# Attention plus routed experts on eight cores: x tiles asked for earlier, a transpose ahead, finer last pieces, and one block's row sums moved ahead of its neighbour's maxima

**Profiler page.** How to read it: one execution, slowest core, us unless ns; L and a number is a source line. 1 busy time by engine, 2 the same in 40 slices (tenths; PEclk the granted TensorE clock), 3 DMA queues, 4 the chain that set the end, 5 groups by cost and what they waited for, 6 DMA issues and landing times.

```text
span 1356.8 us, 24530 instructions; the slowest of 8 cores (1352.3 to 1356.9 us)
## 1 busy us (share of the span) xinstructions
PE 1322.0 (97%) x8612; PEld 819.1 (60%) x8750; DVE 879.6 (65%) x1378; ACT 572.7 (42%) x767; POOL 437.2 (32%) x395
## 2 busy tenths in 40 slices
PE   6999999999999999999999999999999999999997
PEld 2455444467666666666666666666666666666653
DVE  3798688767787887878878643645454444545363
ACT  4666243434443444444443243434343343434342
POOL 1011000002543545435452424333432433333431
PEclk9999999999999999999999999999999999999999
DMA  9998668852487767677562244474646465663546
GB/s 213 282 258 182 165 194 222 250 186 79 109 158 169 136 138 169 122 183 127 140 142 36 74 75 100 98 146 80 138 73 139 79 141 86 124 133 63 79 66 129
DMA packets 59051, 185.99 MB, mean 137 GB/s; under 512 B 15569, under 2 KB 15953, under 8 KB 56338
## 3 DMA queue, kind: packets, MB, share of 16 engines
q0 software_dynamic: 28768, 86.29, 39.0%
q1 hardware_dynamic: 25984, 83.40, 18.8%
q10 hardware_dynamic: 4178, 14.72, 3.1%
HBM read 202.70 MB, written 87.29 MB: 214 GB/s over the span
## 4 chain that ended last, share of the span: by engine, by line
PE 91%; DMA 3%; DVE 2%; issue 1%; ACT 1%; DVEq 1%; ACTq 0%; POOL 0%; SPq 0%; POOLq 0%
PE pS L1260 30%; PE pO L1277 30%; PE pE L1328 9%; PE pO L1241 5%; PE pO L1159 4%; PE pS L1241 3%; PE pS L1159 2%; PE pO L1217 2%; PE pO L1260 1%; PE pE L1320 1%; DMA Wv<-wvT 1%; DMA xin<-x 1%; DMA fin<-out 1%; PE pS L1217 1%; PE pE L1150 1%
## 5 line engine op out<-in xcount | busy, mean ns | idle before, releaser
L1277 PE MATMUL pO<-V,ring 128*128 128x512 bf16 x1917 | 462.0, 379 | 8.3 <-ACT stag L1096 2.5
L1260 PE MATMUL pS<-Qb,xnT 128*128 128x256 bf16 x3840 | 458.3, 273 | 0.2 <-DVE run L701 0.2
L1260 PEld LDWEIGHTS pS<-Qb,xnT 128*128 128x128 bf16 x3840 | 374.9, 98 | 90.5 <-issue 0.4
L701 DVE TENSOR_TENSOR run<-run,pS 128x512 f32<-128x512 f32 x225 | 154.7, 688 | 321.8 <-ACT ring L1115 314.3
L1115 ACT COPY ring<-pS 128x512 f32<-128x512 f32 x240 | 140.4, 585 | 461.7 <-PE pS L1260 430.6
L1277 PEld LDWEIGHTS pO<-V,ring 128*128 128x128 bf16 x2016 | 195.6, 98 | 198.9 <-issue 6.5
L623 DVE SCALAR_TENSOR_TENSOR dump<-px,nmean,G 128x1024 uint8<-128x1024 f32 x192 | 252.6, 1316 | 26.0 <-DMA px<-x 6.4
L775 DVE TENSOR_TENSOR ring<-ring,pM 128x1024 f32<-128x1024 f32 x128 | 155.3, 1215 | 2.5 <-issue 2.4
L515 POOL DMA_INDIRECT We<-s_W,widx x78 | 86.2, 1105 | 214.4 <-PE pE L1328 144.3
L1127 ACT ACTIVATE ring<-ring,cst_s 128x1024 bf16<-128x1024 f32 x128 | 147.5, 1153 | 2.7 <-DVE ring L775 2.7
L1328 PE MATMUL pE<-We,xgT 128*128 128x512 bf16 x604 | 143.1, 379 | 1.1
(11 more groups left out here) (159 smaller groups left out, 1001.5 us busy)
## 6 DMA issues: line engine op xcount, KB each, us to landing
px<-x SPq DMA_DIRECT2D x64, 512.0 KB, 5.6
xin<-x SPq DMA_DIRECT2D x32, 512.0 KB, 6.5
s_W<-ewp POOLq DMA_DIRECT2D x32, 512.0 KB, 8.8
out<-px SPq DMA_DIRECT2D x32, 512.0 KB, 6.8
out<-stag POOLq DMA_DIRECT2D x30, 512.0 KB, 7.1
s_xnb<-xnb SPq DMA_DIRECT2D x32, 256.0 KB, 5.5
s_Q<-Qst ACTq DMA_DIRECT2D x14, 512.0 KB, 7.3
Qb<-s_Q ACTq DMA_DIRECT2D x14, 512.0 KB, 4.0
```

Source lines behind the costliest of these rows:

```text
L701: v.tensor_tensor(rn, rn, ps, op=Alu.max).then_inc(v_max, 1)
L1260: mm = t.matmul(out, xnT4[:, 2 * k + kt, dc, :], rows[:, dc, :], start=(dc == 0), stop=(dc == 7))
L1277: mm = t.matmul(pO[q][:, h * 512:(h + 1) * 512], ptile(c, kt, q), V3[:, 2 * k + kt, h * 512:(h + 1) * 512], start=(k + kt == 0), stop=(k = ...
```

**Old kernel.**

| what | value |
|---|---|
| measured time, 3 runs | 1358.1 to 1359.52 us, median 1359.03 us |
| profiled execution | 1358.46 us, span of its slowest core 1356.8 us |
| TensorE matmul busy | 1322.0 us, 97% of the span |
| VectorE / ScalarE / GpSimd busy | 879.6 / 572.7 / 437.2 us |
| granted TensorE clock, by core | 0.998 to 1.0 |
| chain that ended last | PE 91%, DMA 3%, DVE 2%, issue 1%, ACT 1% |
| exponential of a 128x1024 tile (L1127) | 1153 ns each |
| last P V matmuls (L1289) end; four final multiply-adds (L945) | 1350.64 us; 1348.75 to 1351.49 us |

**Reference program.**

```python
xn = _layernorm(x)                                   # x: (8, 4096, 1024) f32
Q, K, V = xn @ Wq.T + bq, xn @ Wk.T + bk, xn @ Wv.T + bv
attn = softmax((Q @ K.T) * 1024 ** -0.5)
chosen = argmax(xn @ gate_w.T)                       # one of 8 experts for each token
expert_out = xn @ expert_w[chosen].T
out = x + attn @ V + (xn + expert_out)
```

**Modification.** Tiles 6 and 7 of x get statistics of their own in place of a common pair (`GROUPS`), and the statistics of tile 5 come behind the first V tile. The fifth x tile is asked for behind Wv chunk 1 and the sixth behind chunk 4, in place of 4 and 6. `turn(1)` stands ahead of the first product with Wv, and the transposes and products of the first three tiles are put in another order on TensorE and ScalarE. The row sums of block 14 are computed at step 236 ahead of the maxima of block 15, in place of step 238. The two last reads have a semaphore each, and the last 512 columns are finished and stored as two pieces of 256.

```diff
-GROUPS = [(i,) for i in range(6)] + [(i, i + 1) for i in range(6, NT, 2)]
-STAT_AFTER = {1: 5, 2: 6, 3: 7, 5: 8}
-STAT_AFTER.update({i: i // 2 + 6 for i in range(6, NT - 6, 2)})
+GROUPS = [(i,) for i in range(8)] + [(i, i + 1) for i in range(8, NT, 2)]
+STAT_AFTER = {0: (5,), 2: (6,), 3: (7,), 4: (8,), 5: (9,)}
+STAT_AFTER.update({i: (i // 2 + 7,) for i in range(6, NT - 6, 2)})
+PIECES = ((0, 0, 512), (0, 512, 512), (1, 0, 512), (1, 512, 256), (1, 768, 256))
...
             for i in range(4):
                 load_x(i)
-            sy.wait_ge(ld_wv[4], 16)
-            load_x(4)
+            for i, k in ((4, 1), (5, 4)):
+                sy.wait_ge(ld_wv[k], 16)
+                load_x(i)
             sy.wait_ge(ld_wv[6], 16)
             store_xn(0)
-            load_x(5)
...
-                if k >= 6:
-                    load_wqk(k - 6)
-                if k >= 16:
-                    if k == 16:
+                if k >= 7:
+                    load_wqk(k - 7)
+                if k >= 17:
+                    if k == 17:
                         g.wait_ge(v_gx, 1)
-                    load_wqk(k - 3)
+                    load_wqk(k - 4)
...
             for c in range(-LEAD, LAST + 1):
-                if c % 16 == 14 and 0 <= c < NP:
+                if c == NP - 20:
+                    row_sums(NB - 1)
+                if c % 16 == 14 and 0 <= c < NP and c != NP - 18:
                     row_sums(c // 16 + 1)
...
-            v.wait_ge(ld_fin, 32)
-            for n in range(4):
-                q, h = divmod(n, 2)
-                v.wait_ge(t_fin, max(n, 1))
-                if n == 0:
-                    v.wait_ge(v_l, NB)
+            v.wait_ge(v_l, NB)
+            for n, (q, o, w) in enumerate(PIECES):
+                v.wait_ge(t_fin, (1, 1, 2, 3, 3)[n])
+                v.wait_ge(ld_fin[q], 16)
...
             small(0)
             norm(0)
+            small(1)
+            norm(1)
+            keep(0)
+            keep(1)
             a.wait_ge(t_bv, 1)
             a.copy(bvb[:], pS[:]).then_inc(a_bv, 1)
-            keep(0)
-            small(1)
-            norm(1)
             small(2)
-            keep(1)
             norm(2)
+            keep(2)
             small(3)
-            keep(2)
             norm(3)
             keep(3)
             small(4)
...
                 if i == 6:
+                    small(7)
                     norm(7)
                 if i >= 6 and i % 2 == 0 and i + 2 < NT:
-                    small(i // 2 + 4)
+                    small(i // 2 + 5)
...
             turn(0)
-            t.wait_ge(a_xnT, 1)
-            for dc in range(3):
-                t.wait_ge(ld_wv[dc], 16)
-                vmm(0, dc)
             turn(1)
+            for i in range(2):
+                t.wait_ge(a_xnT, i + 1)
+                for dc in range(3):
+                    if i == 0:
+                        t.wait_ge(ld_wv[dc], 16)
+                    vmm(i, dc)
             t.wait_ge(ld_wv[3], 16)
-            vmm(0, 3)
-            t.wait_ge(a_xnT, 2)
-            for dc in range(4):
-                if dc == 2:
-                    turn(2)
-                vmm(1, dc)
+            for i in range(2):
+                vmm(i, 3)
+            turn(2)
             t.wait_ge(ld_wv[4], 16)
             for i in range(2):
                 vmm(i, 4)
             t.wait_ge(a_xnT, 3)
             t.wait_ge(a_bv, 1)
             for dc in range(5):
-                if dc == 3:
-                    turn(3)
                 vmm(2, dc)
             for dc in range(5, 8):
                 t.wait_ge(ld_wv[dc], 16)
...
+                if dc == 6:
+                    turn(3)
```

More of the change, by code:

```diff
@@ L294, in build_nc @@
         st_out = sem("st_out")
-        ld_fin = sem("ld_fin")
+        ld_fin = [sem(f"ld_fin{q}") for q in range(2)]
         t_fin = sem("t_fin")
@@ L418, in _ @@
             sy.wait_ge(st_y[1], 16 * 19)
-            sy.dma_start(fin[:, 0:D], out_h[S - 256:S - 128, :]).then_inc(ld_fin, 16)
-            sy.dma_start(fin[:, D:2 * D], out_h[S - 128:S, :]).then_inc(ld_fin, 16)
-            for n in range(4):
-                q, h = divmod(n, 2)
+            sy.dma_start(fin[:, 0:D], out_h[S - 256:S - 128, :]).then_inc(ld_fin[0], 16)
+            sy.dma_start(fin[:, D:2 * D], out_h[S - 128:S, :]).then_inc(ld_fin[1], 16)
+            for n, (q, o, w) in enumerate(PIECES):
                 sy.wait_ge(v_fin, n + 1)
[L424 to L427, removed]
+                sy.dma_start(out_h[S - 256 + q * 128:S - 128 + q * 128, o:o + w],
+                             fin[:, q * D + o:q * D + o + w]).then_inc(st_fin, 16)
+            sy.wait_ge(st_fin, 16 * len(PIECES))
         @blk.gpsimd
@@ L645, in _ @@
                                 op=Alu.add).then_inc(v_V, 1)
-                if i in STAT_AFTER:
-                    stat(STAT_AFTER[i])
+                for k in STAT_AFTER.get(i, ()):
+                    stat(k)
                 if i == 8:
@@ L937, in _ @@
                     route(ROUTE_AT[c])
-            v.wait_ge(ld_fin, 32)
-            for n in range(4):
-                q, h = divmod(n, 2)
-                v.wait_ge(t_fin, max(n, 1))
-                if n == 0:
-                    v.wait_ge(v_l, NB)
-                v.scalar_tensor_tensor(fin[:, n * 512:(n + 1) * 512],
-                                       pO[q][:, h * 512:(h + 1) * 512], linv[:, q:q + 1],
-                                       fin[:, n * 512:(n + 1) * 512],
+            v.wait_ge(v_l, NB)
+            for n, (q, o, w) in enumerate(PIECES):
+                v.wait_ge(t_fin, (1, 1, 2, 3, 3)[n])
+                v.wait_ge(ld_fin[q], 16)
+                f = fin[:, q * D + o:q * D + o + w]
+                v.scalar_tensor_tensor(f, pO[q][:, o:o + w], linv[:, q:q + 1], f,
                                        op0=Alu.mult, op1=Alu.add).then_inc(v_fin, 1)
@@ L969, in norm @@
             def norm(i):
-                if i < 6:
+                if i < 8:
                     a.wait_ge(p_nmr, i + 1)
                 elif i % 2 == 0:
-                    a.wait_ge(p_nmr, i // 2 + 4)
+                    a.wait_ge(p_nmr, i // 2 + 5)
                 if i >= 4:
```

**Outcome.** The edit hardly moved the run time (+0.22%).

The changed kernel took 1361.53 us (median of 12 runs, 1361.06 us the lowest) against 1358.57 us for the kernel before, measured side by side: a ratio of 1.0022, 95% interval 1.0013 to 1.0032. That is 3.0 us slower, and just above the range that was forecast. A ratio is taken over all the other runs, so it need not be the quotient of the two medians.

A forecast was written before the change was run, and what follows sets the result against it. TensorE was taken as busy for 97% of the span, so only its idle time could change. The terms -1.4 + 1.1 + 0.9 - 0.1 gave +0.5 us: 1359.4 us, between 1356.9 and 1361.3 us.

The forecast's parts named there:

- A later start: Border of block 14: with the sums first, the first subtraction starts about 3.2 us later and the scaling copies 0.9 us later.
- 0.9 us lost: Border of block 14: TensorE waits for the scaling copies, which start 0.9 us later than before; counted as +0.9 us.
- The opening: Start of the kernel, up to the products with Wv: 1.4 us gained by early tiles, 1.1 us lost by `small(7)`.
- The loss: Opening, ScalarE's chain at tile 7: the extra `small(7)` adds another step that TensorE waits for, 1.1 us lost.
- The gain: Opening: products of tile 1 with three chunks fall into the wait for Wv, 1.4 us gained.
- The end: Last multiply-add and stores: two half pieces end 0.2 us later and store less at once, 0.1 us gained.
- the separate semaphore for each read: End of the kernel: the earlier read gives nothing, as the last matmul released the last multiply-add almost at once.

**Why the prediction was wrong.**

The prediction said almost no change: a sum of +0.5 us and a time of 1359.4 us. Measured side by side the kernel before took 1358.57 us and the changed kernel 1361.53 us, 3.0 us more. The direction of its sum was right and its size was not.

**The main cause** is the move of block 14's row sums ahead of block 15's maxima. Added alone to the kernel before it took the median from 1359.5 to 1361.0 us (ratio 1.0020), and the mean span of the eight cores up by 1.5 us; the whole change, on another chip, took that mean up by 2.4 us. It acts in two parts:

- *A later start, forecast.* The prediction worked out that the first subtraction of block 15 would be pushed back by some 3.2 us, its exponential with it, and the scaling copies behind that by 0.9 us. Measured on core 7, the slowest, the subtraction came 3.0 us later and the copies 0.8 us; that core had reached the border 0.15 us earlier, and the idle time of TensorE there grew from 1.31 to 2.20 us, by 0.89 us. This step was right within 0.2 us. When the copies were put ahead of the exponential, the idle time fell to 1.83 us on seven of eight cores, so ScalarE's order is part of the link; the rest is the exponential itself, late behind its subtraction.
- *The clock, not forecast.* The step that failed is the last of that sentence, "0.9 us lost": it took TensorE's idle time for the whole price. After 2.1 to 2.2 us of idle time the granted clock fell to half on five of eight cores, for some 3.4 us on the slowest, and the work there took 1.53 us longer on the slowest core. With 1.31 us of idle time no core of the traces lost its clock. When the idle time was filled with 16 matmuls whose results nobody uses, and the late start was left as it was, the clock held on all eight cores, and the kernel took 1360.2 us where the kernel before took 1359.5 us. The time is that of the slowest core, and in 18 of 20 runs of the changed kernel that core had a mean granted clock of 0.998 or less, against 11 of 54 runs of the kernel before. Where in the run it was lost only the traces say: in one profile of the changed kernel the slowest core lost it at the border, and in a second one it lost it near 297 us, behind another gap of 2.31 us.

**The opening** was forecast as 1.4 us won and 1.1 us lost, 0.3 us won in all. The loss was sized rightly: the extra logarithm and exponential for tile 7 alone raised TensorE's idle time between 46 and 54 us from 0.33 to 1.31 us in the mean of the cores, and pairing tiles 6 and 7 again took it to 0.29 us. The gain was mis-sized, because it was read off one core. Core 7, from whose trace it was worked out, was the latest of the eight in the opening, and it did win 1.3 us (tile 3 from 32.77 to 31.46 us); the mean of the eight won only 0.6 us in that profile and 0.3 to 0.6 us in five others with the new opening. The end of the last product with Wv came 0.6 us later in the mean in the changed kernel's first profile and 0.9 us in its second. With the row sums put back in their old place, the kernel with the new opening and the new end was still at 1360.5 us against 1359.5 us, and with tiles 6 and 7 paired again as well at 1359.6 us against 1358.7 us: what the opening itself costs in time is not settled.

**The end** was forecast as 0.1 us won, and that, too, was read off core 7. There it lost a little: from the end of the last matmul to the end of the last multiply-add it is 1351.49 - 1350.64 = 0.85 us before and 1353.97 - 1352.91 = 1.06 us after, since two instructions of 256 columns wait behind one another where one of 512 stood, and the span ends another 0.2 us later. The forecast that the separate semaphore for each read gives nothing holds on core 7, where the last matmul releases the last multiply-add in both kernels, but not on every core. On cores 0 and 4 of the kernel before, VectorE waited for the reads so long (2.1 us) that the last multiply-add ended 1.65 and 1.63 us behind the last matmul; after the change it is 1.06 us on all eight, though in two other kernels with the new end three cores still waited that long for a read.

The multiply-adds of core 0 before, from its timeline:

```profile
1348.52 2.73 DVE L945 SCALAR_TENSOR_TENSOR fin<-pO,linv,fin 128x512 f32<-128x512 f32 x4 [2.12 <-DMA fin<-out]
```

From the last matmul to the end of the span the mean of the eight cores is 5.5 and 5.6 us in the two profiles with the old end and 5.1 to 5.4 us in the six with the new one, so in the mean the end won 0.1 to 0.5 us. That is less than the cores differ among themselves there, 4.0 to 7.2 us in the kernel before.

On the slowest core the account closes: it comes to the border 0.15 us earlier, starts block 15 with 0.89 us more of idle time, loses 1.53 us to the clock, and 0.2 + 0.2 us at the end, 2.7 us in all, where its span went from 1356.9 to 1359.6 us. Since core 7 was the latest of the eight in the opening before, this account shows no cost of the opening. What stays open is the 0.9 us by which the kernel with the row sums back and tiles 6 and 7 paired again is above the kernel before, at an interval of 1.0000 to 1.0021.

**What to carry to other kernels.**

Where TensorE is busy without a break, price a longer gap twice: its own length, and a stretch at half clock that may follow it; compare the gap with the longest one in the trace after which the clock still held, and look at the granted clock of every core in windows of a few microseconds. Before a step is moved ahead on one engine, follow what it pushes back through the fixed order of the next engine: the sums were ready 5 us earlier here and their user ran 0.8 us later. And a gain in a stage that depends on arriving data is read from all cores, not from the latest one.

**What the runs showed of the hardware that was not expected.**

- At the border the clock fell after TensorE had started again, not during the gap: in core 7 of the changed kernel the gap lasted from 1312.69 to 1314.89 us at a granted 1.00, and the level was 0.68 in the microsecond from 1315 us and 0.50 in the two after it. Behind the last matmul, where TensorE stays idle, it does fall during the idle time (0.50 from 1354 us on core 0 of the kernel before). At the border the time at the low level, and not the gap, is what the matmuls pay for.
- The same gap does not always cost the clock. With 2.09 to 2.21 us idle it fell on five of eight cores in two profiles and on one of seven in a third; with 1.83 us on none of seven, with 2.31 and 2.55 us on the one core that had each, with 1.31 us on none of 24. The Trainium skill, page "TensorE: Matmul & The Clock Gate", section "What's actually happening", calls the number of slow matmuls at a kernel's start run-variable. Here it is the fall behind a gap that varies, with five such cores in one profile of the changed kernel and one in the next; no run here shows whether the reason is the same.
- Adding 1.9 us of matmuls whose results are not used, in time that was idle, cost nothing at the border: from the last score matmul to the first of the last 32 P V matmuls it is 43.5 to 43.7 us on all cores, and 43.5 to 43.7 or 45.1 to 45.2 us without them.
